# Attention kernel: weight quantisation steps moved and regrouped, and the image token products put into four column groups

**Profile.** The page is one execution under the profiler, slowest core; times in us unless marked ns, Lnnn a source line. Parts: engine busy times, 40 slices in busy tenths (PEclk is TensorE's granted clock), DMA queues, the critical chain, the costliest instruction groups (busy, mean ns, idle before and its releaser), DMA issues.

```text
span 159.8 us, 3578 instructions; the slowest of 8 cores (157.9 to 159.8 us)
## 1 busy us (share of the span) xinstructions
PE 149.6 (94%) x1386; PEld 107.6 (67%) x1386; DVE 105.5 (66%) x285; ACT 73.6 (46%) x185; POOL 26.5 (17%) x42
## 2 busy tenths in 40 slices
PE   4999999995999999995999989999999999999993
PEld 1334855463576779764789767979937986588492
DVE  0247733889709959999998586562425795981882
ACT  3021554750944726619328375165022354536561
POOL 3141000606010401445200000000070004010100
PEclk9999999999999999999999999999999999999999
DMA  3999999999600007994000025003220350000001
GB/s 86 205 262 277 181 260 260 212 340 287 274 10 0 0 8 172 267 314 205 5 8 6 0 33 234 0 0 133 63 71 4 131 131 4 4 2 2 4 0 66
DMA packets 5318, 18.06 MB, mean 113 GB/s; under 512 B 1227, under 2 KB 1619, under 8 KB 4214
## 3 DMA queue, kind: packets, MB, share of 16 engines
q1 hardware_dynamic: 5302, 17.83, 40.0%
HBM read 16.45 MB, written 1.32 MB: 111 GB/s over the span
## 4 chain that ended last, share of the span: by engine, by line
PE 43%; DVE 19%; DMA 14%; issue 11%; SPq 7%; ACT 3%; POOL 0%; POOLq 0%; DVEq 0%; ACTq 0%
DMA ctx_raw<-in_ctxT 14%; PE bank L1151 6%; PE bank L1222 5%; PE bank L1230 4%; PE bank L1174 4%; PE bank L1290 3%; DVE pr L781 3%; PE bank L1203 3%; PE bank L1317 2%; PE bank L1130 2%; SPq L275 2%; SPq L278 2%; PE bank L1190 2%; DVE negmax L766 2%; DVE w_amax L806 1%
## 5 line engine op out<-in xcount | busy, mean ns | idle before, releaser
L513 ACT ACTIVATE pT<-bank 128x512 f32<-128x512 f32 x16 | 9.6, 601 | 12.9 <-PE bank L1203 12.9
L507 ACT ACTIVATE pr<-bank,negmax 128x252 f32<-128x252 f32 x32 | 14.7, 472 | 0.0
L781 DVE TENSOR_SCALAR pr<-pr,rinv 128x252 f32<-128x252 f32 x32 | 13.4, 460 | 0.6
L491 ACT ACTIVATE v<-bank 128x512 f32<-128x512 f32 (+1 forms) x16 | 9.6, 598 | 8.1 <-PE bank L1174 4.2
L482 ACT ACTIVATE kT<-bank 128x504 f32<-128x504 f32 x16 | 9.6, 598 | 6.6 <-PE bank L1151 6.6
L788 DVE COPY oT<-bank 128x256 f32<-128x256 f32 x8 | 3.4, 423 | 13.3 <-PE bank L1222 13.3
L1203 PE MATMUL bank<-ident,pr 128*128 128x128 f32 x64 | 10.2, 281 | 2.0 <-DVE pr L782 1.9
L432 POOL TENSOR_TENSOR rstd<-var,minus_half 128x1 f32<-128x1 f32 (+1 forms) x4 | 2.5, 618 | 55.2 <-DVE var L676 41.9
L1203 PEld LDWEIGHTS bank<-ident,pr 128*128 128x128 f32 x64 | 7.1, 140 | 6.2 <-DVE pr L782 2.8
L505 ACT ACTIVATE pr<-shift 128x8 f32<-128x8 f32 x16 | 3.4, 215 | 17.0 <-DVE shift L768 17.0
L416 POOL TENSOR_TENSOR w_q<-w_raw,w_unit 128x1024 bf16<-128x1024 f32 x4 | 7.7, 1920 | 21.2 <-DVE w_raw L834 21.2
(11 more groups left out here) (163 smaller groups left out, 350.5 us busy)
## 6 DMA issues: line engine op xcount, KB each, us to landing
w_ipa<-in_W_ipa SPq DMA_DIRECT2D x2, 768.0 KB, 19.1
ctx_raw<-in_ctxT SPq DMA_DIRECT2D x2, 514.0 KB, 14.1
a_wq<-in_Wq SPq DMA_DIRECT2D x2, 512.0 KB, 15.1
a_wv<-in_Wv SPq DMA_DIRECT2D x2, 512.0 KB, 14.6
a_wo<-in_Wo SPq DMA_DIRECT2D x1, 1024.0 KB, 12.0
w_raw<-in_w_fc SPq DMA_DIRECT2D x1, 1024.0 KB, 8.6
w_raw<-in_w_proj SPq DMA_DIRECT2D x1, 1024.0 KB, 10.7
b_wq<-in_b_Wq SPq DMA_DIRECT2D x1, 1024.0 KB, 8.1
```

The source lines that it names most:

```text
L491: act.activation(v[j // G % 2][0:m, j % G, :], value_bank(j)[0:m, :], ACT.Copy).then_inc(S["v_done"], 1)
L507: m = act.activation(pr[q][:, b, 0:ORG], s_view[q][:, b, 0:ORG], ACT.Exp, bias=negmax[q][:, 0, b:b + 1], accum_out=sums[q][:, 0, b:b + 1])
L781: dve.tensor_scalar(pr[q][:, b, 0:ORG], pr[q][:, b, 0:ORG], rinv[q][:, 0, b:b + 1], None, ALU.mult)
```

**Timings so far.**

| what | value |
|---|---|
| time, median of 3 runs | 162.09 us (161.56 to 162.64) |
| profiled execution: its own time | 162.13 us |
| profiled execution: span, slowest of 8 cores | 159.8 us (cores 157.9 to 159.8) |
| busy PE / DVE / ACT / POOL | 149.6 / 105.5 / 73.6 / 26.5 us |
| PE busy in 36 to 40 us, and in 70 to 74 us | 2.06 of 4.00, and 2.28 of 4.00 us |
| PE busy in 94 to 98 us, and in 104 to 110 us | 3.55 of 4.00, and 5.64 of 6.00 us |
| PE busy in 40 to 70 us, and in 74 to 94 us | all of it |
| DVE busy in 58 to 74 us | 15.62 of 16.00 us |
| one block maximum of a weight piece (L806), one sum (L834) | 1.21, 1.21 us |
| `hidden_bias` and `lifting_identities` on DVE | from 76.16 to 77.80 us |
| granted TensorE clock | 1.0 in all 40 slices |

**Reference program.**

```python
def layernorm(x): return (x - mean(x)) / sqrt(var(x) + 1e-5)

# stage A: cross attention, 16 heads of 64; context = ctx_768 (256 tokens of 192), the last 4 are image tokens
q   = x @ Wq + x @ q_down @ q_up * alpha/32          # likewise k and v, of the first 252 context tokens
out = attention(q, k, v) + attention(q, ipa @ Wk_ipa, ipa @ Wv_ipa)   # two softmaxes, 252 and 4 columns
x   = x + out @ Wo + bo + out @ o_down @ o_up * alpha/32              # q from layernorm(x)

# stage B: causal self attention, 16 heads, 64 tokens, with an extra relative term R @ D_ntT in the logits
x   = x + attn(layernorm(x))

# stage C: feed forward with block quantised operands (blocks of 32, shared exponent, 3 mantissa bits)
quant(v): e = floor(log2(max|v| of the block)); return round(v / 2**(e-3)) * 2**(e-3)
h   = gelu(quant(x) @ quant(w_fc).T + b_fc)
x   = x + quant(h) @ quant(w_proj).T + b_proj
```

**Modification.** The weight pieces of stage C are handled at other steps. Units and sums of the first pieces are grouped behind `head_outputs(0)` of step 2, the later ones spread to step 9; the transposes of the first two pieces stand at steps 6 and 8 apart. `finish_weights` waits for a normalisation that is past (`p_norm`), and so does the split of the context's low part. `hidden_bias` and `lifting_identities` go from step 8 to step 14, the four output LoRA products stand together in step 4 in other banks, `r_copy(0)` stands ahead of `bq_copy(0, 0)`, and `skew(0)` ahead of three small loads. The filler products of TensorE at the start are 5 and 10 where they were 18 and 6.

The image products no longer accumulate over the two chunks in PSUM. Each of the four (keys or values, chunk 0 or 1) has 32 output rows of its own. ScalarE copies three of the four; the two key chunks are added in the product with `pick`, two identities one above the other, which stands where a transpose was; the two value chunks are added by VectorE (`image_sum`). Left out below: the buffers' and semaphores' names, new counts of `ipa_done`, the wait of `image_values` for `image_ready`, and two waits of the moved LoRA banks.

```diff
@@ -186,7 +187,7 @@
             ctx_raw, alpha_in = ctx_in[:, 0:2 * TB * CTX].rearrange("p (k n) -> p k n", k=2), ctx_in[:, 2 * TB * CTX:]
 
             sb("b_weights_end", [P, 1276], F32, scope)
-            image = sb("image", [2 * IMAGE, ID], F32, scope)
+            image = sb("image", [4 * IMAGE, ID], F32, scope)
             ipaT = sb("ipaT", [CP, CK, IMAGE], F32, scope)
         with ExitStack() as scope:
             w_raw = sb("w_raw", [P, 2, HK * D], F32, scope)
...
@@ -231,8 +232,8 @@
         k_bank, v_bank, s_bank, pt_bank, pv_bank, turn = bank[0], bank[1], bank[2:4], bank[4], bank[5], bank[6:8]
         s_view = [a[:].rearrange("p (b j) -> p b j", b=TB) for a in s_bank]
         wo_bank = [bank[7], bank[1]]
-        lora_bank = dict(zip(MERGES, (bank[n] for n in (0, 1, 2, 3, 4, 5, 4, 5, 6, 7, 6, 7, 7, 6, 7, 6))))
-        ipa_bank = [bank[2], bank[7]]
+        lora_bank = dict(zip(MERGES, (bank[n] for n in (0, 1, 2, 3, 4, 5, 4, 5, 6, 7, 6, 7, 0, 1, 6, 7))))
+        ipa_bank, kipa_bank = [bank[2], bank[7]], [bank[3], bank[6]]
 
         t6, t7 = turn
         b_xnT_bank, b_r_bank = [t7, bank[0]], [t6, bank[1]]
...
@@ -358,14 +357,17 @@
                 for h in range(RB):
                     row = q * RH + h * NB
                     sp.dma_start(b_nd[q][row:row + NB, h, :], d["b_nd"]).then_inc(S["ld_nd"], 16)
+            sp.wait_ge(S["v_full"], STEPS)
+            sp.dma_start(b_wp[:], d["b_Wproj"]).then_inc(S["ld_wp"], 16)
+            sp.wait_ge(S["fc_part"], 3)
+            sp.dma_start(fcrow_dram.rearrange("n k p -> k n p"), fc_part[:]).then_inc(S["fcrow_stored"], 16)
+
+            sp.wait_ge(S["wt_done"], 4)
+            skew(0)
             sp.wait_ge(S["fcrow_stored"], 16)
             sp.wait_ge(S["fcrow_zero"], 1)
             for n in range(3):
                 sp.dma_start(fcrow[32 * n:32 * n + 1, :], fcrow_dram[n:n + 1].rearrange("n k p -> n (k p)")).then_inc(S["fcrow_done"], 16)
-
-            sp.wait_ge(S["v_full"], STEPS)
-            sp.dma_start(b_wp[:], d["b_Wproj"]).then_inc(S["ld_wp"], 16)
-            skew(0)
             skew(1)
             sp.wait_ge(S["y_done"], 1)
             sp.dma_start(out[0:P, :], yo[0][:]).then_inc(S["stored"], 16)
@@ -386,6 +388,8 @@
 
                 low = slice(CR, P)
                 pool.wait_ge(S["ctx_hi_ready"], 2 * t + 2)
+
+                wait(pool, S["p_norm"], 2 * t)
                 pool.tensor_tensor(ctx_lo[t][:], ctx_raw[:, 0, :], ctx_hi[t][:].bitcast(F32), ALU.subtract).then_inc(S["ctx_lo_ready"], 1)
 
                 pool.wait_ge(S["ctx_lo_ready"], t + 1)
...
@@ -413,6 +417,8 @@
 
                 a, cols, part = weight_piece(f)
                 pool.wait_ge(S["wq_sum"], f + 1)
+
+                pool.wait_ge(S["p_norm"], (4, 6, 10, 12)[f])
                 pool.tensor_tensor(w_q[:, a, cols].rearrange("p (n k) -> p n k", k=BLK), w_raw[:, a, cols].rearrange("p (n k) -> p n k", k=BLK),
                                    w_unit[:, a, part].unsqueeze(2).to_broadcast([P, W_BLOCKS // 2, BLK]), ALU.subtract).then_inc(S["wq_done"], 1)
 
@@ -445,10 +451,8 @@
                     values_low()
                 if i == 3:
                     split_ctx(1)
-                if i in (7, 8):
-                    finish_weights(i - 7)
-                if i in (10, 11):
-                    finish_weights(i - 8)
+                if i in (7, 9, 13, 15):
+                    finish_weights((7, 9, 13, 15).index(i))
 
             stage_b_zeros()
             inverse_root(3, slice(1, 2))
@@ -469,12 +473,15 @@
             def image_copy(h):
 
                 act.wait_ge(S["ipa_full"], 2 * h + 1)
-                act.activation(image[:, h * HALF:(h + 1) * HALF], ipa_bank[h][:2 * IMAGE], ACT.Copy).then_inc(S["ipa_done"], 1)
+                for start in (0, 2 * IMAGE):
+                    rows = 2 * IMAGE if start == 0 else IMAGE
+                    src = 0 if start == 0 else 3 * IMAGE
+                    act.activation(image[start:start + rows, h * HALF:(h + 1) * HALF], ipa_bank[h][src:src + rows], ACT.Copy).then_inc(S["ipa_done"], 1)
 
             def image_keys_copy(h):
 
                 act.wait_ge(S["ipa_full"], 2 * h + 2)
-                src = ipa_bank[h][:, 0:G * B * IPA].rearrange("p (h n) -> p h n", h=G)
+                src = kipa_bank[h][:, 0:G * B * IPA].rearrange("p (h n) -> p h n", h=G)
                 act.activation(kipa[:, G * h:G * h + G, :], src, ACT.Copy).then_inc(S["ipa_done"], 1)
 
             def key_copy(i):
@@ -745,10 +752,23 @@
                     part, src = w[:, j // 2, j % 2], lora_bank[key, j][:]
                 dve.scalar_tensor_tensor(part, src, alpha[:, a:a + 1], part, ALU.mult, ALU.add).then_inc(S["lora_merged"], 1)
 
-            def keys_low(h):
+            def image_pick():
+
+                dve.wait_ge(S["ld_ident"], 16)
+                for a in range(2):
+                    rows = slice(a * IMAGE, (a + 1) * IMAGE)
+                    dve.tensor_copy(pick[rows], ident[rows, a * IMAGE:a * IMAGE + B * IPA]).then_inc(S["pick_ready"], 1)
+
+            def image_sum(h):
+
+                dve.wait_ge(S["ipa_done"], 3 * h + 2)
+                rows, cols = slice(2 * IMAGE, 3 * IMAGE), slice(h * HALF, (h + 1) * HALF)
+                dve.tensor_tensor(image[rows, cols], ipa_bank[h][rows], image[rows, cols], ALU.add).then_inc(S["image_ready"], 1)
+
+            def keys_low(h, parts=range(2)):
 
                 cols = slice(h * HALF, (h + 1) * HALF)
-                for k in range(2):
+                for k in parts:
                     dve.wait_ge(S["wk_hi_ready"], 2 * h + k + 1)
                     dve.tensor_tensor(wk_lo[:, k, cols], a_wk[:, h, k], wk_hi[:, k, cols].bitcast(F32), ALU.subtract).then_inc(S["wk_split"], 1)
 
@@ -955,8 +975,9 @@
             scale_alpha()
             ctx_high(0)
             merge("k", 0)
+            keys_low(0, [0])
             merge("k", 1)
-            keys_low(0)
+            keys_low(0, [1])
             first_norm()
             merge("q", 0)
             merge("q", 1)
@@ -964,11 +985,13 @@
             merge("v", 0)
             merge("v", 1)
             values_low()
+            image_pick()
+            image_sum(0)
             merge("v", 2)
             merge("v", 3)
-            maxima(0)
             merge("k", 2)
             merge("k", 3)
+            maxima(0)
             maxima(1)
             norm(0)
             keys_low(1)
@@ -976,9 +999,6 @@
             for i in range(STEPS):
                 if i:
                     norm(i)
-                if i == 8:
-                    hidden_bias()
-                    lifting_identities()
                 if i == 9:
                     add_bias("a", 0)
                     add_bias("a", 1)
@@ -986,51 +1006,52 @@
                     a_residual(0)
                     b_input(0)
                 if i == 13:
+                    r_copy(0)
                     bq_copy(0, 0)
                 if i == 15:
                     bq_copy(0, 1)
                 if i % 2 and i < STEPS - 1:
                     maxima(i + 1)
                     maxima(i + 2)
+                if i % 2 == 0 and i:
+                    head_outputs(i // 2 - 1)
                 if i == 0:
                     merge("q", 2)
                     merge("q", 3)
                     ctx_high(1)
                 if i == 2:
                     weight_units(0)
+                    image_sum(1)
+                    weight_sums(0)
+                    weight_units(1)
                 if i == 3:
-                    weight_sums(0)
+                    weight_sums(1)
                 if i == 4:
-                    weight_units(1)
-                if i == 5:
-                    weight_sums(1)
-                    weight_units(2)
-                if i == 6:
-                    weight_sums(2)
-                    weight_units(3)
-                if i == 7:
-                    weight_sums(3)
-                if i == 12:
-                    add_bias("b", 0)
-                if i % 2 == 0 and i:
-                    head_outputs(i // 2 - 1)
-                if i == 3:
                     merge("o", 0)
                     merge("o", 1)
-                if i == 4:
+                if i == 5:
                     merge("o", 2)
                     merge("o", 3)
+                if i == 6:
+                    weight_units(2)
+                    weight_transposes(0)
+                if i == 7:
+                    weight_sums(2)
                 if i == 8:
-                    weight_transposes(0)
+                    weight_units(3)
                     weight_transposes(1)
+                if i == 9:
+                    weight_sums(3)
                 if i == 10:
                     weight_transposes(2)
                 if i == 11:
                     bxnT_copy(0)
                 if i == 12:
                     weight_transposes(3)
-                if i == 13:
-                    r_copy(0)
+                    add_bias("b", 0)
```

(56 more changed lines are left out.)

**Effect.** The edit cost 5.1% of the run time.

| kernel | median | runs | ratio to before, 95% interval |
|---|---|---|---|
| before | 161.82 us | 161.48 to 162.64 | 1 |
| after | 170.19 us | 169.71 to 170.78 | 1.051 (1.045 to 1.057) |

The account below looks back on a forecast made before the run. Until 35.4 us the second context load was to bound, then TensorE and VectorE in turn. 162.1 - 1.9 - 1.7 - 0.6 - 0.4 + 0.7 + 0.6 = 158.8 us; predicted 158.7 us, range 156.9 to 160.8.

Parts of the forecast that it names:

- That should hold the transposes by about 0.7 us.: Nearly 5 us of VectorE work in one block ahead of step 3's normalisation would delay the transposes: plus 0.7 us.
- The second stall: TensorE's 1.7 us wait for a key copy; step 7's maxima coming over 3 us earlier would remove it: minus 1.7 us.
- VectorE's full stretch: 58 to 74 us, VectorE full; a weight sum and a units group would be taken out there.
- The first stall: TensorE's 1.9 us wait for a normalised tile, slow beside GpSimd's context split; the split would come behind it: minus 1.9 us.
- The image products, minus 0.9 and plus 0.3: Second group, 1.84 us in the full stretch, nearly halved by four column groups; product with pick may double the turns' 0.35 us.
- An earlier relative copy: May give 0.4 us of the small stall near 104 us: minus 0.4 us.
- The start gives nothing: No gain from the first 35 us, fewer filler products included; the second context load sets the pace until 35.4 us.
- The hidden bias holds the last transposes: Hidden bias (1.6 us) at step 14 may delay the last transposes: plus 0.6 us.
- The way to a slower end: 5 us block and late hidden bias stall TensorE some 4.5 us, full stretch gains nothing: about 163.5 us; over 1% slower 0.04.

**Why the prediction was wrong.**

The kernel got 8.4 us slower (170.19 us against 161.82, ratio 1.051), where 158.7 us was forecast. **The main cause is the place of one call: the copy of the head outputs moved ahead of the weight work of its step.** The copy takes the products of probabilities and values out of PSUM, so it waits for TensorE. VectorE keeps its program order, so weight work that used to run in that wait now runs after it, ahead of the normalisation and the maxima that TensorE needs. Putting the copy back behind the weight units and sums, with all the rest of the change kept, gave 162.44 us, 0.986 of the kernel before measured beside it; giving the kernel before nothing but VectorE's new order gave 170.68 us beside 162.04. So the order is both needed for the loss and enough for it. In that last kernel the waits of TensorE cost 4.9 us on every core, and a lower TensorE clock behind them another 1.4 to 4.4 us on five of the eight cores, the slowest among them.

Point by point:

- *"That should hold the transposes by about 0.7 us."* This is the step that failed. It was seen that the weight work at step 2 would stand behind the copy and leave the idle time unused, and it was priced as one short wait. Measured at that place: 2.71 us of wait for the transposes of step 3, 1.37 us for the key copy behind them, and a granted clock of 0.50 from 54 to 58 us. Ten key and value products then took 4.4 us (55.33 to 59.75) where the ten of before, back to back at the full clock, took some 2.6. Together TensorE lost 6.8 us between the transposes of steps 2 and 4.
- Two reasons why the 0.7 was so far off can be read from the trace. The slack was counted wrong: TensorE comes to these transposes early, as the output LoRA products that filled 1.1 us ahead of them had moved to step 4. With those products left in their place, and the image sum (0.69 us) out of the block, the kernel before with VectorE's new order had a wait of 1.41 us there and not 2.71, which is still twice the 0.7. And the maxima for steps 4 and 5 stand behind the normalisation; from them go exponentials, then the key copy, then the next keys. ScalarE idled 5.21 us for the maxima until 53.68 us and copied keys that TensorE had long made only at 54.69, so the delay reached TensorE a second time. The prediction followed the block to its first reader only.
- The rule that an engine's queue is first in, first out is also in the Trainium skill ("PSUM — Partial Sum Buffer", Engine vs sequencer instructions), for VectorE, ScalarE and GpSimd. The trace agrees: VectorE was idle for 6.13 us ahead of the copy, with 5.1 us of work queued behind it, though the weights of its first piece, issued at 33.9 us, had landed 8.0 us later.
- *The second stall would go (minus 1.7 us), as VectorE's full stretch is thinned.* It didn't, and the reason is the same. Units and a transpose stand behind the copy of step 6, for which VectorE idled 4.58 us; TensorE then waited 1.71 us for keys, as it had before, and the clock fell to 0.73 in 80 to 86 us. With the copy behind at step 2 alone the kernel took 163.30 us and 1.007 of before, with it behind at all steps 162.44 us and 0.986, measured at different times. By the times the copy at steps 6 and 8 costs 0.9 us, by the ratios 3.4. Where the copy stands behind everywhere, the two cores whose clock stayed at 1.00 there wait 0.65 and 0.69 us for this key copy (others, at a clock of 0.81, 0.2 us or nothing): with the order right, some 1.0 of the 1.7 us would have come.
- *The first stall, minus 1.9 us, by keeping GpSimd's split off the normalisation.* Right in mechanism and size: that normalisation took 0.61 us after and 2.54 before, and the wait of TensorE for it went. In all 32 such instructions fell from 13.4 to 10.3 us. The Trainium skill ("SBUF — State Buffer", Terms) states that VectorE and GpSimd arbitrate for one port pair, held for the whole instruction. The trace agrees: before, GpSimd's split ran from 36.30 to 38.93 us, and the normalisation begun at 36.54 us ended only behind it, at 39.08. A part was given back: the next normalisation, now beside the split, took 0.99 us where it had taken 0.61.
- *The image products, minus 0.9 and plus 0.3.* Four column groups took 1.06 us instead of 1.91 for the second group, as forecast. The product with `pick` took 1.06 us where the turn had taken 0.42, so plus 0.6 and not 0.3, and VectorE has the image sum, 0.69 us, on top. On TensorE 0.2 us are left, not 0.6. No experiment ran this part alone.
- *An earlier relative copy, minus 0.4 us.* That wait (0.36 us for `rT` at 104.64 us) is gone. In the same part a wait for a key copy grew from 0.45 to 1.18 us, with VectorE's new order alone it was 1.45, and with the copy put back 0.43, so this too hangs on the order.
- *The start gives nothing.* On the slowest core the shorter filler left a wait of 1.96 us ahead of the first keys (0.19 to 1.36 us, or none, on the others), with the clock at 0.50 from 12 to 14 us, and the second key tile came 1.0 us later; a wait of 1.1 us for an exponential came at 33 us; at 38 us TensorE was 1.2 us ahead of before all the same. With the copy put back and the short filler kept the kernel took 162.44 us, so the start isn't where the time went.
- *The hidden bias holds the last transposes, plus 0.6 us.* The wait was 0.86 us.
- The way to a slower end was named, the block stalling TensorE for its whole length less some slack, with 163.5 us and a chance of 0.04 for anything slower by over 1%. It had the right place, but neither the second reader nor the clock, and so stopped 6.7 us short.

What the rest of the change is worth isn't settled. With the copy put back the ratio is 0.986 (0.978 to 0.994), 1.4% or some 2.3 us, less than the 3.3 us forecast for the whole. But when these two were measured the chip showed stretches of a clock of 0.81 with TensorE fully busy. The kernel before took 164.14 us then and 162.04 us at another time, and how much the other kernel lost by such stretches is not known. How the gain splits was not measured.

The share of the low clock can be read from the kernel before with VectorE's new order, as its eight cores have the same waits to within 0.1 us from step 2 on. On three of them the clock stayed at 1.00, on five it fell towards 0.50 behind the waits of 1.41 and 1.71 us, and those lost 1.4 to 4.4 us more between the same two instructions. So on the slowest core the waits and the clock each have about half of the loss. Filling one wait only is not enough: twelve filler products in the wait of step 3 kept the clock up for the transposes (0.66 us, not 1.11), but on five of eight cores it fell in the next wait, and the time was 171.12 us. With the copy put back seven cores wait at most 0.2 us at a time from 46 to 62 us, one waits 1.14 us for a key copy, and the clock stayed at 1.00 on all eight.

**What to carry to other kernels.**

On an engine that keeps program order, put work that depends on nothing recent ahead of an instruction that waits for another engine, not behind it; the idle time shown ahead of that instruction is the room there is. When a block of work is moved behind such a wait, follow it to every reader downstream (normalisation, maxima, exponential, copy, next product), count the slack after all other moves of the same change, and add what a lower clock may cost behind the waits: here that was as much again as the waits. The time is that of the slowest core, so it is enough that the clock falls on one. Spreading the work over more steps helped little if each piece still stood behind the wait: that kernel took 1.045 where the grouped one took 1.051, while moving the one waiting instruction gave 0.986.

**What the runs showed of the hardware.**

- The granted clock of TensorE fell to 0.50, the 1.2 GHz level, behind waits that I had taken for short: after one of 2.71 us and one of 1.37 us with 1.1 us of transposes between them, and at the start after one of 1.96 us. Products of 512 columns then came every 0.43 us instead of every 0.23. Before, waits of 1.95 and 1.70 us, each alone in full work, left it at 1.0.
- The same waits don't give the same clock. With VectorE's new order in the kernel before, all eight cores waited 1.41 or 1.42 us and then 1.70 or 1.71 us; three kept 1.00 and took 162.8 to 164.8 us, and on five the clock fell for a while, on the slowest to 0.65, 0.50 and 0.57 in the three stretches of 4 us from 54 us on, and they took 165.5 to 168.3 us.
- A clock of 0.81 came without any wait: with the copy put back, TensorE was busy for all of 22 to 34 us on the slowest core, and the granted clock was 0.81 in it, with products of 512 columns every 0.26 us. The four kernels traced at that time have such stretches on some of their cores, in those traced at another time the clock is under 1.00 only behind waits.
